# Attention with an FP4 feed-forward: VectorE's rounding of h cut into pieces among its maxima tiles, and GpSimd's restoring of h moved behind the maxima's parts

## The chip, the cores and the metric

One Trainium2 chip, one of its cores. The time is device microseconds (us) of one execution. The kernel before took 887.78 us (median of 3 runs, 886.66 to 890.0). The engines are called as the profile calls them: PE is TensorE (PEld its weight loads), DVE is VectorE, ACT is ScalarE, POOL is GpSimd, SP is SyncE with the DMA queue.

## What is computed

x is (4, 1024, 128) in float32. From one layernorm of x two branches start, and both are added to x.

```python
xn = layernorm(x)
# attention: 16 heads of 8
q, k, v = split(xn @ W_qkv.T + b_qkv)
att = softmax(q @ k.T / sqrt(8)) @ v            # per batch and head, 1024 x 1024
x1 = att @ W_out.T + b_out
# feed-forward, every operand rounded to FP4 in blocks of 16 along the last dimension
def fp4(t):                                     # t in blocks tb of 16
    scale = maximum(max(abs(tb)) / 6, 1e-12)
    return nearest(tb / scale, [0, .5, 1, 1.5, 2, 3, 4, 6]) * scale
gate, up = fp4(xn) @ fp4(w_gate).T, fp4(xn) @ fp4(w_up).T      # 352 columns
h = silu(gate) * up
x2 = fp4(h) @ fp4(w_down).T
return x + x1 + x2
```

"Rounding h" is fp4(h). It runs on chunks of 4 token tiles (128 partitions x 1408 elements, 88 blocks per partition), in seven operations: DVE takes the block maxima, the scale, its reciprocal and a slightly smaller copy of that; POOL multiplies h by it; DVE takes the power of two under each value ("binades") and makes an offset from it; POOL adds and subtracts the offset, which rounds, and multiplies by the scale ("restore").

## The kernel before, in words

**The front** (about 121 us) works on 8 chunks of 512 tokens: layernorm, q and k in bfloat16 parts sent to DRAM and read back as stacks, v, the feed-forward's gate and up products, and h = silu(gate) * up, written by DVE one tile of 352 columns at a time (`gate`, L604). h is not rounded there.

**The attention** is 16 groups, each one batch and 4 heads, in 16 steps of 128 keys by 512 queries each, with the two query halves one after the other. A step of PE (`group`, L1033) has two equal half-steps. A half-step is one *maxima tile* (two matmuls of 512 columns into one of the two buffers `mxbank`, L936), two score matmuls for ACT's exponentials (L965), and eight weighing matmuls of the step before (`weigh`, L998). The maxima tiles belong to the rows ahead: a softmax needs each row's maximum before its exponentials, so steps 4 to 11 of group G make the 16 maxima tiles of group G+1's first half, steps 12 to 15 the first 8 tiles of its second half, and steps 0 to 3 of the next group the other 8.

DVE reduces each tile of 1024 columns to one number per row (`maxima`, L647). PE may fill tile n only when DVE has read tile n-2, since there are two buffers:

```python
if s == 0:
    wait(pe, max_read, G * 32 + half * 16 + n - 1)
```

After 16 tiles DVE transposes the 16 maxima (`turn_maxima`, L655), POOL splits them into three bfloat16 parts (`max_parts`, L442, four short operations), SP sends these through DRAM into three rows of the query stack, and the scores of that half wait for them (`qrow_in`).

**The job steps** are steps 4 to 7 of each group: behind its two half-steps PE does one job of the feed-forward there. Steps 4 and 6 turn a tile of the rounded h (three transposes, L980), steps 5 and 7 multiply it with w_down (six matmuls, L983); ACT copies the result out (L830, L832), and POOL adds it to x (`add_ffn`). A group does two tiles, so a chunk of rounded h serves two groups, 2c and 2c+1.

**Where h is rounded before.** Nothing is planned at run time; each engine runs its list in order. On DVE, in `group` (L661), right behind `turn_maxima(G, 1)` and before the first maxima tile of the next group: in even groups up to 12 `scales_h` of chunk G/2+1 as four operations in a row (L210 to L216), in odd groups up to 13 `offset_h` as two in a row (L223, L226). So each of these stands at the beginning of the job steps. On POOL, in `group` (L458): `scale_h` in even groups, `round_h` (L414, L416) in odd ones ahead of `add_ffn`, `restore_h` behind `add_ffn` and ahead of `max_parts(G + 1, 0)`. Chunk 0 is rounded between the front and group 0: `scales_h(0)` on DVE before the first maxima tile, `offset_h(0)` after four tiles.

PE and ACT run groups 1 to 14 as a loop of seven passes of two groups, so PE branches back behind groups 2, 4, ..., 12. DVE and POOL have all groups written out.

Of the kernel before, what the change touches and what calls it, by code (L numbers as in the profile page):

```python
# [8 lines left out]
ALU = mybir.AluOpType  # L9
ACT = mybir.ActivationFunctionType  # L10
AX_X = mybir.AxisListType.X
# [5 lines left out]
FF = 352  # L17
BLOCK = 16
TILES = B * T // P
BT = T // P  # L20
# [31 lines left out]

WSTEPS, XSTEPS, HSTEPS = 4, 9, 4

# [16 lines left out]
def build(nc, x, wqkv, bqk_in, bv_in, wout, bout, wgate, wup, wdown, out):  # L71
# [10 lines left out]
    with ExitStack() as ctx:  # L82
# [295 lines left out]
        def _(pool):  # L378
# [79 lines left out]
            def group(G, par, last):  # L458
                if not last:
                    group_values(G + 1, 1 - par)  # L460
                max_parts(G, 1)
                add_bias(G)
                if G % 2 == 0 and G < GROUPS - 2:
                    scale_h(G // 2 + 1)
                if G % 2 == 1 and not last:
                    round_h(G // 2 + 1)
                add_ffn(G)
                if G % 2 == 1 and not last:
                    restore_h(G // 2 + 1)
                if not last:  # L470
                    max_parts(G + 1, 0)

            pool.wait_ge(vg_zero, 1)
            pool.wait_ge(v_ready, CHUNKS * CT)
            group_values(0, 0)
            scale_h(0)
            round_h(0)
# [7 lines left out]
        def _(dve):  # L485
# [114 lines left out]
            def gate(c, k):  # L600
# [4 lines left out]
                                        ALU.mult).then_inc(gated, 1)  # L605

            dve.wait_ge(b_in, 64)
            dve.wait_ge(init_ok, 1)
            for c in range(-1, CHUNKS):
                if c >= 0:  # L610
                    third_parts(c)
                if c + 1 < CHUNKS:
                    scales_x(c + 1)
                if c >= 0:
                    gate(c, 0)
                    gate(c, 1)
# [8 lines left out]
                else:  # L625
                    gate(c, 2)
                    gate(c, 3)

            def scales_h(c):

                at = c * HSTEPS + (WSTEPS + CHUNKS * XSTEPS)
                wait(dve, hq_ready, c)
                block_scales(dve, h_chunk(c), HB, amax_h, at, h_scales)

            def offset_h(c):

                dve.wait_ge(h_scaled, c + 1)
                binades(h_a, h_b).then_inc(quant_step, 1)
                dve.wait_ge(quant_step, c * HSTEPS + (WSTEPS + CHUNKS * XSTEPS + HSTEPS))
                round_offset(h_b).then_inc(h_binades, 1)  # L640

# [19 lines left out]
            def group(G, par, first, last):  # L661
                maxima(G, 1, 2 * (LEAD - BT), 16)
                turn_maxima(G, 1)
                if last:
                    reciprocals(G - 1, 1 - par)
                if not last:
                    if G % 2 == 0 and G < GROUPS - 2:
                        scales_h(G // 2 + 1)
                    if G % 2 == 1:
                        offset_h(G // 2 + 1)  # L670
                    maxima(G + 1, 0, 0, 16)
                    if not first:
                        reciprocals(G - 1, 1 - par)
                    turn_maxima(G + 1, 0)
                    maxima(G + 1, 1, 0, 2 * (LEAD - BT))

            scales_h(0)
            maxima(0, 0, 0, 4)
            offset_h(0)
            maxima(0, 0, 4, 16)  # L680
# [47 lines left out]
        def _(act):  # L728
# [59 lines left out]
            deviations(slice(0, 8), 0)  # L788
            act.wait_ge(b_in, 64)
            normalised(0)  # L790
            xn_turned(0)
            first_parts(0)
            normalised(1)
# [67 lines left out]
        def _(pe):  # L861
# [193 lines left out]

            pe.wait_ge(gated, CHUNKS * CT)
            pe.wait_ge(ones_in, 64)
            pe.wait_ge(stacks_in, 16 * STACK_DMAS)
            for k in range(LEAD):
                row_scores(0, 0, k // BT, k % BT)  # L1060
            group(0, 0, True, False, 1)
# [46 lines left out]
```

## Time and profile before

| | before |
|---|---|
| median of 3 runs | 887.78 us |
| the profiled execution | 887.41 us, of which the span is 885.6 us |
| PE, busy share of the span | 87% |
| DVE | 85% |
| ACT | 73% |
| POOL | 20% |
| the chain that ended last | PE 45%, DVE 42%, issue 6%, ACT 5% |
| mean granted clock of PE | 0.928 |

Busy is the time in which an engine has an instruction of work under way. The chain is followed back from the last instruction, at each step to what released it, so its shares say whose work set the end. A stretch between two transposes of DVE (L655) is a whole number of tiles, so the lengths of such stretches can be compared from group to group. Group G's transpose of its second half stands before its job steps, the transpose of group G+1's first half stands at the end of step 11, and the stretch between the two holds 16 maxima tiles, the job steps and, where there is one, the rounding of h. Groups 14 and 15 round nothing.

### The profile page before, as it was taken

What the parts mean: (1) busy time and instruction counts of PE and PEld (TensorE: products, weight loads), DVE (VectorE), ACT (ScalarE), POOL (GpSimd) and SP (SyncE); (2) the same over time, 40 slices, a digit from 0 to 9 for tenths busy, and PEclk for the clock granted to TensorE, in tenths of its full rate; (3) what the DMA queues carried; (4) which work ended last, traced back from release to release, by engine and by line L of the source; (5) the groups of instructions that cost most, each with busy time, mean ns of one, the idle gap of its engine ahead of it and who ended that gap; (6) DMA issues with size and microseconds to landing.
All of it is one profiled execution on the core that took longest, in us unless ns stands there. A gap on an engine that the chain in (4) does not pass through costs nothing.

```text
span 885.6 us, 19717 instructions
## 1 busy us (share of the span) xinstructions
PE 768.9 (87%) x6813; PEld 258.1 (29%) x6813; DVE 753.5 (85%) x869; ACT 645.1 (73%) x1246; POOL 176.6 (20%) x226
## 2 busy tenths in 40 slices
PE   2678768899987998889897989898989898999997
PEld 1345421223222222222222323232322232323243
DVE  7898979899997898879897998899879988999752
ACT  2565520698977897879796878788878877898963
POOL 5100023104220412032202320142005100510100
PEclk9699975799999999989998989999989989999998
DMA  5244422002112011110202020202020202020261
GB/s 140 69 130 170 147 91 38 3 16 51 45 22 48 21 35 33 32 36 16 52 16 52 16 52 14 52 18 52 15 52 17 51 15 53 16 52 17 68 176 48
DMA packets 53076, 45.37 MB, mean 51 GB/s; under 512 B 19920, under 2 KB 41824, under 8 KB 52960
## 3 DMA queue, kind: packets, MB, share of 16 engines
q1 hardware_dynamic: 52960, 43.84, 19.4%
q8 instruction: 70, 1.15, 0.6%
q14 instruction: 46, 0.38, 0.2%
HBM read 20.20 MB, written 23.58 MB: 49 GB/s over the span
## 4 chain that ended last, share of the span: by engine, by line
PE 45%; DVE 42%; issue 6%; ACT 5%; DMA 1%; SPq 0%; ACTq 0%; POOL 0%; POOLq 0%
DVE mx L647 30%; PE obank L998 17%; PE mxbank L936 15%; PE bank L983 4%; PE bank L965 3%; ACT probs L821 2%; ACT o_e L839 2%; PE mxbank L911 2%; PE mxbank L913 1%; DVE amax_h L210 1%; DVE late L578 1%; PE mxbank L1026 1%; PE bank L980 1%; DMA x_all<-in_x 1%; DVE late L226 1%
## 5 line engine op out<-in xcount | busy, mean ns | idle before, releaser
L647 DVE TENSOR_REDUCE mx<-mxbank 128x1 f32<-128x1024 f32 x512 | 591.7, 1214 | 76.9 <-PE mxbank L936 76.6
L821 ACT ACTIVATE probs<-bank 128x512 f32<-128x512 f32 x1024 | 548.2, 596 | 132.3 <-PE bank L965 114.8
L936 PE MATMUL mxbank<-kst,qst 48*128 48x512 bf16 x1024 | 328.8, 404 | 58.8 <-DVE mx L647 33.7
L998 PE MATMUL obank<-probs,v_g 128*32 128x256 f32 x4096 | 337.9, 403 | 12.8 <-ACT o_e L839 12.6
L965 PE MATMUL bank<-qst,kst 51*128 51x512 bf16 x1024 | 321.6, 394 | 0.0
L998 PEld LDWEIGHTS obank<-probs,v_g 128*32 128x32 f32 x4096 | 82.0, 109 | 224.5 <-issue 131.9
L936 PEld LDWEIGHTS mxbank<-kst,qst 48*128 48x128 bf16 x1024 | 61.3, 95 | 276.0 <-DVE mx L647 183.2
L965 PEld LDWEIGHTS bank<-qst,kst 51*128 51x128 bf16 x1024 | 67.2, 94 | 13.8 <-ACT probs L821 11.3
L448 POOL TENSOR_TENSOR mrow<-mxT,zero 128x32 bf16<-128x32 f32 x32 | 11.9, 372 | 275.5 <-DVE mxT L655 275.5
L440 POOL COPY v_g<-v_all 128x288 f32<-128x288 f32 x16 | 7.6, 472 | 247.7 <-PE obank L998 161.3
L983 PE MATMUL bank<-wdT,wguT 128*128 128x128 f32 (+1 forms) x192 | 34.0, 320 | 0.0
L786 ACT ACTIVATE probs<-mxbank 128x352 f32<-128x352 f32 x32 | 14.7, 460 | 26.3 <-PE mxbank L913 26.3
L435 POOL TENSOR_TENSOR x_all<-x_all,ffn 128x256 f32<-128x256 f32 x16 | 11.7, 730 | 104.6 <-ACT ffn L832 104.6
L983 PEld LDWEIGHTS bank<-wdT,wguT 128*128 128x128 f32 (+1 forms) x192 | 27.4, 215 | 15.6 <-ACT probs L821 15.6
L911 PE MATMUL mxbank<-wguT,late 128*128 128x352 f32 x64 | 28.4, 529 | 2.2 <-ACT late L780 2.2
L832 ACT ACTIVATE ffn<-bank 128x128 f32<-128x128 f32 x32 | 8.9, 277 | 26.2 <-PE bank L983 26.2
L604 DVE TENSOR_TENSOR h_all<-probs,mxbank 128x352 f32<-128x352 f32 x32 | 15.9, 515 | 13.6 <-ACT probs L786 13.6
L913 PE MATMUL mxbank<-wguT,late 128*128 128x352 f32 x64 | 26.5, 498 | 0.0
L414 POOL TENSOR_TENSOR late<-late 128x1408 f32<-128x1408 f32 x8 | 25.4, 3171 | 3.8 <-DVE late L226 3.8
L416 POOL TENSOR_TENSOR late<-late 128x1408 f32<-128x1408 f32 x8 | 25.4, 3173 | 0.6
L219 POOL TENSOR_TENSOR late<-h_all,amax_h 128x1408 f32<-128x1408 f32 x8 | 20.7, 2586 | 19.7 <-DVE amax_h L216 19.7
L839 ACT ACTIVATE o_e<-obank 128x512 f32<-128x512 f32 x32 | 19.3, 603 | 4.9 <-PE obank L998 4.9
(99 smaller groups left out, 451.2 us busy)
## 6 DMA issues: line engine op xcount, KB each, us to landing
stacks_dram<-qk_p SPq DMA_DIRECT2D x96, 128.0 KB
o_dram<-o_e SPq DMA_DIRECT2D x30, 256.0 KB, 2.1
qst<-stacks_dram SPq DMA_DIRECT2D x32, 192.0 KB, 3.7
kst<-stacks_dram SPq DMA_DIRECT2D x32, 192.0 KB, 4.5
x_all<-in_x SPq DMA_DIRECT2D x4, 512.0 KB, 5.9
out_y<-h_all SPq DMA_DIRECT2D x8, 256.0 KB, 2.4
rowmax_dram<-mrow SPq DMA_DIRECT2D x96, 8.0 KB
late<-o_dram SPq DMA_DIRECT2D x3, 512.0 KB, 5.3
```

Source lines behind the costliest of these rows:

```text
L219: return engine.tensor_tensor(blocks(dst), blocks(src), scale.unsqueeze(2).to_broadcast([P, n, BLOCK]), ALU.mult)
L414: nc.gpsimd.tensor_tensor(h_a, h_a, h_b, ALU.add).then_inc(h_step, 1)
L416: nc.gpsimd.tensor_tensor(h_a, h_a, h_b, ALU.subtract).then_inc(h_step, 1)
L647: nc.vector.tensor_reduce(mx[:, half, col:col + 1], mxbank[n % 2][:, :], AX_X, ALU.max).then_inc(max_read, 1)
L821: nc.scalar.activation(probs[:, slot(G, s), ORDER[j], :], bank[e % 3][:, :], ACT.Exp, scale=SCALE).then_inc(probs_ready, 1)
L839: nc.scalar.activation(o_e[:, half, :], obank[:, :], ACT.Copy).then_inc(o_evac, 1)
L911: nc.tensor.matmul(mxbank[k % 2][:, 0:FF], xqT[:, c % 2, k * P:(k + 1) * P], wguT[:, 0, 0:FF], start=True, stop=True)
L913: nc.tensor.matmul(mxbank[k % 2][:, 512:512 + FF], xqT[:, c % 2, k * P:(k + 1) * P], wguT[:, 1, 0:FF], start=True, stop=True).then_inc(gat ...
L936: m = nc.tensor.matmul(mxbank[n % 2][:, s * 512:(s + 1) * 512], qst[64 * p:64 * p + KROWS, par, half, i, t * P:(t + 1) * P], kst[64 * p:64 ...
L965: nc.tensor.matmul(bank[e % 3][:, :], kst[64 * p:64 * p + SROWS, par, st // CT, i, st % CT * P:(st % CT + 1) * P], qst[64 * p:64 * p + SRO ...
L983: m = nc.tensor.matmul(dst[:, 0:P], hqT[0:rows, j * P:(j + 1) * P], wdT[0:rows, j, :], start=(j == 0), stop=(j == 2))
L998: m = nc.tensor.matmul(obank[32 * k:32 * k + 32, cols], v_g[:, par, st, k, :], probs[:, slot(G, s), k, cols], start=(st == 0 and part == 0 ...
```

## The change

The rounding of a chunk on DVE is cut into four pieces for the even group and four for the odd one (`rounding_share`). Even: block maxima of the first half of the chunk, of the second half, scale and reciprocal, the smaller copy. Odd: binades of the first half, of the second, offset of the first half, of the second. Piece i stands between maxima tiles 2i and 2i+1 of the next group's first half, so one piece falls into each job step. The counts of `quant_step` follow (7 a chunk in place of 4). On POOL `restore_h` stands behind `max_parts(G + 1, 0)`.

For chunk 0 the even pieces stand in the front's last pass, between `third_parts(7)` and `gate(7, 0)`; the odd ones stand together behind the first four maxima tiles. POOL does `scale_h(0)` before `group_values(0, 0)`.

At PE's entry to the attention, the first maxima tile waits for the second to last tile of h in place of the last, and the wait for `ones_in` comes behind the leading tiles. ACT waits for the biases (`b_in`) behind the first chunk's layernorm and its turned copy in place of ahead of them.

```diff
--- before.py
+++ after.py
@@ -50,7 +50,7 @@
 HB = CT * FF // BLOCK
 
 
-WSTEPS, XSTEPS, HSTEPS = 4, 9, 4
+WSTEPS, XSTEPS, HSTEPS = 4, 9, 7
 
 
 FIRST_JOB, JOBS = 4, 4
@@ -465,15 +465,15 @@
                 if G % 2 == 1 and not last:
                     round_h(G // 2 + 1)
                 add_ffn(G)
+                if not last:
+                    max_parts(G + 1, 0)
                 if G % 2 == 1 and not last:
                     restore_h(G // 2 + 1)
-                if not last:
-                    max_parts(G + 1, 0)
+            scale_h(0)
             pool.wait_ge(vg_zero, 1)
             pool.wait_ge(v_ready, CHUNKS * CT)
             group_values(0, 0)
-            scale_h(0)
             round_h(0)
             restore_h(0)
             max_parts(0, 0)
@@ -604,6 +604,61 @@
                 nc.vector.tensor_tensor(h_all[:, at:at + FF], silu[:, k, :], mxbank[k % 2][:, 512:512 + FF],
                                         ALU.mult).then_inc(gated, 1)
 
+            HALF = CT * FF // 2
+            def h_steps(c):
+                return WSTEPS + CHUNKS * XSTEPS + c * HSTEPS
+            def amax_part(c, n):
+                wait(dve, hq_ready, c)
+                src = h_all[:, c * 2 * HALF + n * HALF:c * 2 * HALF + (n + 1) * HALF]
+                nc.vector.tensor_reduce(amax_h[:, 0, n * (HB // 2):(n + 1) * (HB // 2)], blocks(src), AX_X, ALU.max,
+                                        apply_absolute_value=True).then_inc(quant_step, 1)
+            def scale_and_inverse(c):
+                am, sc, r0 = (amax_h[:, i, :] for i in range(3))
+                dve.wait_ge(quant_step, h_steps(c) + 2)
+                nc.vector.tensor_scalar(sc, am, 1.0 / 6.0, 1e-12, ALU.mult, ALU.max).then_inc(quant_step, 1)
+                dve.wait_ge(quant_step, h_steps(c) + 3)
+                nc.vector.reciprocal(r0, sc).then_inc(quant_step, 1)
+            def shrink_inverse(c):
+                dve.wait_ge(quant_step, h_steps(c) + 4)
+                nc.vector.tensor_scalar(amax_h[:, 3, :], amax_h[:, 2, :], 1.0 - 2.0 ** -23, None,
+                                        ALU.mult).then_inc(h_scales, 1)
+            def binades_part(c, n):
+                dve.wait_ge(h_scaled, c + 1)
+                these = slice(n * HALF, (n + 1) * HALF)
+                binades(h_a[:, these], h_b[:, these]).then_inc(quant_step, 1)
+            def offset_part(c, n):
+                dve.wait_ge(quant_step, h_steps(c) + 6 + n)
+                these = slice(n * HALF, (n + 1) * HALF)
+                s = round_offset(h_b[:, these])
+                s.then_inc(quant_step if n == 0 else h_binades, 1)
+            def rounding_share(G, i):
+                c = G // 2 + 1
+                if G % 2 == 0:
+                    if i < 2:
+                        amax_part(c, i)
+                    elif i == 2:
+                        scale_and_inverse(c)
+                    else:
+                        shrink_inverse(c)
+                elif i < 2:
+                    binades_part(c, i)
+                else:
+                    offset_part(c, i - 2)
             dve.wait_ge(b_in, 64)
             dve.wait_ge(init_ok, 1)
             for c in range(-1, CHUNKS):
@@ -611,6 +666,9 @@
                     third_parts(c)
                 if c + 1 < CHUNKS:
                     scales_x(c + 1)
+                if c == CHUNKS - 1:
+                    for i in range(4):
+                        rounding_share(-2, i)
                 if c >= 0:
                     gate(c, 0)
                     gate(c, 1)
@@ -626,19 +684,6 @@
                     gate(c, 2)
                     gate(c, 3)
 
-            def scales_h(c):
-                at = c * HSTEPS + (WSTEPS + CHUNKS * XSTEPS)
-                wait(dve, hq_ready, c)
-                block_scales(dve, h_chunk(c), HB, amax_h, at, h_scales)
-            def offset_h(c):
-                dve.wait_ge(h_scaled, c + 1)
-                binades(h_a, h_b).then_inc(quant_step, 1)
-                dve.wait_ge(quant_step, c * HSTEPS + (WSTEPS + CHUNKS * XSTEPS + HSTEPS))
-                round_offset(h_b).then_inc(h_binades, 1)
             def maxima(G, half, lo, hi):
 
                 for n in range(lo, hi):
@@ -664,19 +709,20 @@
                 if last:
                     reciprocals(G - 1, 1 - par)
                 if not last:
-                    if G % 2 == 0 and G < GROUPS - 2:
-                        scales_h(G // 2 + 1)
-                    if G % 2 == 1:
-                        offset_h(G // 2 + 1)
-                    maxima(G + 1, 0, 0, 16)
+                    for i in range(4):
+                        maxima(G + 1, 0, 2 * i, 2 * i + 1)
+                        if G < GROUPS - 2:
+                            rounding_share(G, i)
+                        maxima(G + 1, 0, 2 * i + 1, 2 * i + 2)
+                    maxima(G + 1, 0, 8, 16)
                     if not first:
                         reciprocals(G - 1, 1 - par)
                     turn_maxima(G + 1, 0)
                     maxima(G + 1, 1, 0, 2 * (LEAD - BT))
 
-            scales_h(0)
             maxima(0, 0, 0, 4)
-            offset_h(0)
+            for i in range(4):
+                rounding_share(-1, i)
             maxima(0, 0, 4, 16)
             turn_maxima(0, 0)
             maxima(0, 1, 0, 2 * (LEAD - BT))
@@ -786,9 +832,9 @@
                 nc.scalar.activation(silu[:, k, :], mxbank[k % 2][:, 0:FF], ACT.Silu).then_inc(silu_ready, 1)
 
             deviations(slice(0, 8), 0)
-            act.wait_ge(b_in, 64)
             normalised(0)
             xn_turned(0)
+            act.wait_ge(b_in, 64)
             first_parts(0)
             normalised(1)
             deviations(slice(8, TILES), 1)
@@ -1053,11 +1099,13 @@
                     for part in range(2):
                         weigh(G, par, STEPS - 1, part)
 
-            pe.wait_ge(gated, CHUNKS * CT)
-            pe.wait_ge(ones_in, 64)
             pe.wait_ge(stacks_in, 16 * STACK_DMAS)
             for k in range(LEAD):
-                row_scores(0, 0, k // BT, k % BT)
+                for part in range(4):
+                    if k == 0 and part % 2 == 0:
+                        pe.wait_ge(gated, CHUNKS * CT - 1 + part // 2)
+                    row_scores(0, 0, k // BT, k % BT, (part,))
+            pe.wait_ge(ones_in, 64)
             group(0, 0, True, False, 1)
             with pe.Fori(0, (GROUPS - 2) // 2) as j:
                 group(j * 2 + 1, 1, False, False, j + 1)
```

## Rows read from the trace of the kernel before

**Rows 1.** Page, part 4: shares of the span, by line, of the chain that ended last

```profile
DVE mx L647 30%; PE obank L998 17%; PE mxbank L936 15%; PE bank L983 4%; PE bank L965 3%; ACT probs L821 2%; ACT o_e L839 2%; PE mxbank L911 2%; PE mxbank L913 1%; DVE amax_h L210 1%; DVE late L578 1%; PE mxbank L1026 1%; PE bank L980 1%; DMA x_all<-in_x 1%; DVE late L226 1%
```

**Rows 2.** Stretches between transposes: length, busy PE, PEld, DVE, ACT, POOL, PEclk, DMA, GB/s

```profile
794.07:815.10 21.03, 20.61 (x218) 6.62 (x210) 18.92 (x19) 18.91 (x39) 2.41 (x6) 1.00 0.06 17
...
209.05:231.49 22.44, 20.79 (x218) 6.86 (x210) 20.52 (x21) 19.04 (x39) 12.40 (x9) 1.00 0.06 16
sum 157.03, PE 145.44 PEld 48.00 DVE 143.65 ACT 133.21 POOL 86.83; mean PE 20.78 PEld 6.86 DVE 20.52 ACT 19.03 POOL 12.40
...
250.25:274.00 23.75, 20.77 (x218) 6.86 (x210) 21.77 (x22) 19.02 (x39) 4.98 (x7) 1.00 0.05 15
340.04:365.30 25.26, 22.28 (x218) 7.40 (x210) 21.88 (x23) 19.07 (x39) 4.98 (x7) 0.93 0.05 14
sum 177.43, PE 156.69 PEld 51.36 DVE 152.83 ACT 133.60 POOL 34.90; mean PE 22.39 PEld 7.34 DVE 21.83 ACT 19.09 POOL 4.99
...
549.02:571.74 22.72, 19.54 (x196) 5.13 (x192) 18.60 (x19) 17.45 (x34) 1.45 (x5) 0.92 0.22 52
sum 144.25, PE 120.67 PEld 30.99 DVE 111.53 ACT 104.69 POOL 8.68; mean PE 20.11 PEld 5.16 DVE 18.59 ACT 17.45 POOL 1.45
```

**Rows 3.** Timeline of DVE in group 14: start, us, engine, line, operation, idle before

```profile
794.20 4.66 DVE L647 TENSOR_REDUCE mx<-mxbank 128x1 f32<-128x1024 f32 x4
799.59 2.35 DVE L647 TENSOR_REDUCE mx<-mxbank 128x1 f32<-128x1024 f32 x2 [0.72 <-PE mxbank L936]
805.36 3.48 DVE L647 TENSOR_REDUCE mx<-mxbank 128x1 f32<-128x1024 f32 x3 [0.72 <-PE mxbank L936]
```

**Rows 4.** Timeline of PE in the same stretch of group 14

```profile
795.39 0.55 PE L980 MATMUL bank<-ident,hq 128*128 128x128 f32 x3
795.87 0.39 PE L936 MATMUL mxbank<-kst,qst 48*128 48x512 bf16 x1
798.08 0.94 PE L983 MATMUL bank<-wdT,wguT 128*128 128x128 f32 x6
798.95 0.39 PE L936 MATMUL mxbank<-kst,qst 48*128 48x512 bf16 x1
```

**Rows 5.** Timeline of DVE at the front's end

```profile
116.52 0.52 DVE L604 TENSOR_TENSOR h_all<-probs,mxbank 128x352 f32<-128x352 f32 x1 [2.54 <-ACT probs L786]
121.17 1.61 DVE L210 TENSOR_REDUCE amax_h<-h_all 128x88 f32<-128x1408 f32 x1
122.82 0.20 DVE L212 TENSOR_SCALAR amax_h<-amax_h 128x88 f32<-128x88 f32 x1
123.79 0.20 DVE L216 TENSOR_SCALAR amax_h<-amax_h 128x88 f32<-128x88 f32 x1
123.92 4.70 DVE L647 TENSOR_REDUCE mx<-mxbank 128x1 f32<-128x1024 f32 x4
```

**Rows 6.** Groups by shape: line, operands, count, busy us, mean ns of one

```profile
L210 DVE TENSOR_REDUCE amax_h<-h_all 128x88 f32<-128x1408 f32 x8 | 12.6, 1581 | 0.0
L210 DVE TENSOR_REDUCE amax<-late 128x32 f32<-128x512 f32 x8 | 5.4, 675 | 0.0
L223 DVE TENSOR_SCALAR late<-late 128x1408 int32<-128x1408 int32 x8 | 6.8, 854 | 0.0
L223 DVE TENSOR_SCALAR probs<-probs 128x512 int32<-128x512 int32 x8 | 3.4, 426 | 0.3
```

**Rows 7.** Timeline of POOL in groups 14 and 5

```profile
795.54 0.73 POOL L426 TENSOR_TENSOR x_all<-x_all,bout_b 128x256 f32<-128x256 f32 x1
...
396.91 3.17 POOL L416 TENSOR_TENSOR late<-late 128x1408 f32<-128x1408 f32 x1
413.01 0.25 POOL L448 TENSOR_TENSOR mrow<-mxT,zero 128x32 bf16<-128x32 f32 x1 [6.87 <-DVE mxT L655]
```

**Rows 8.** Timeline of DVE in group 4

```profile
341.79 0.51 DVE L212 TENSOR_SCALAR amax_h<-amax_h 128x88 f32<-128x88 f32 x1
```

**Rows 9.** Timeline of ACT at the front's beginning

```profile
25.18 0.22 ACT L744 ACTIVATE std<-varE 128x24 f32<-128x24 f32 x1 [1.81 <-DVE varE L505]
```

## The prediction

> **What bounds the kernel now.** I read the page's chain of waits first [rows 1]. It is a relay between DVE's reduction of maxima tiles (line 647) and PE's three kinds of matmul (936, 965, 998). Neither alone is the bound: with two buffers, whichever is late holds up the other. So busy shares say little, and I compared stretches of equal work: from the transpose after a group's second half to the next one, that is 16 maxima tiles with the four job steps [rows 2]. Group 14, which rounds nothing, takes 21.03 us. The odd groups, which have the offset of h, take 22.44 us, and seven of them 157.03. The even groups, which have the scales of h, take 23.75 to 26.48 us, and seven of them 177.43. Seven times 21.03 is 147.2. So the rounding costs 9.8 us in the odd groups and 30.2 in the even ones. Together 40.0 us could go, if its DVE work lay wholly beside other work.
>
> The rows of group 14 show whether there is such cover [rows 3]. DVE waits for PE three times within the job steps, two of these 0.72 us, and is busy for 18.92 of the 21.03 us [rows 2]. The reason is on PE [rows 4]: two half-steps take 798.08 - 795.87 = 2.21 us, 1.105 each, and a job 0.48 us (three transposes) or 0.87 us (six matmuls) more. A tile on DVE takes 1.13 us (two in 2.35, less the slower start). Without jobs the two are even; the jobs make PE the later one by 2 x (0.48 + 0.87) = 2.7 us in four steps. Before, the DVE work for h stands ahead of all of that: PE has two buffers' head start, then stands, and the time lost in front is not won back by the idle time behind.
>
> The even groups lose more than their DVE work. With PE's granted clock at 1.00 such a group took 23.75 us, in group 4 with 0.93 it took 25.26 [rows 2]: PE's long wait is followed by a stretch at the lower of its two levels. The odd groups wait too and stay at 1.00.
>
> **The even groups after the change.** The pieces, from rows of the operations themselves: the reduction of 1408 elements takes 1581 ns, of 512 elements 675 [rows 6], so 1.01 ns per element; 704 elements come to 0.87 us, less the overlap of 0.07 of neighbours in the timeline: 0.80. Scale and reciprocal took 123.79 - 122.82 = 0.97 us, I take 1.0; the last copy 0.20 [rows 5], with its wait 0.24. Together 2.84.
>
> Now the order, in us from the transpose at 794.07, where group 14 starts the first tile at 0.13 and PE fills tile 2 at 1.80 [rows 3, 4]. A tile can be reduced 0.64 us after its fill began (fill 8 would be at 10.65, tile 8 starts at 11.29). A fill waits for the tile two before, and 0.1 us for the news of it.
> - Tile 0 ends at 1.26, piece 0 at 2.06, tile 1 at 3.19. PE is ready for fill 3 at 2.91 and gets it at 3.29: 0.38 lost.
> - Tile 2 ends at 4.32, piece 1 at 5.12, tile 3 at 6.25. Fill 5 would be at 6.37 and tile 3 is free by then: nothing more lost.
> - Tile 4 ends at 7.38, piece 2 at 8.38, tile 5 at 9.51. Fill 7 would be at 9.06 and comes at 9.61: 0.55 more.
> - Tile 6 ends at 10.64, piece 3 at 10.88, tile 7 at 12.01; tile 8 is filled for 12.22 in place of 11.29.
>
> So an even group is 0.93 us longer than group 14: of 2.84 us 1.91 hides behind PE's jobs. PE's waits are 0.4 and 0.55 us, shorter than what the odd groups have now at clock 1.00, so I leave the clock up. Seven groups cost 6.5 us and the gain is 30.2 - 6.5 = 23.7. The bounds are 0 (all hidden) and 2.72 us a group, what the old block cost with the clock kept.
>
> **The odd groups after the change.** 1408 elements take 854 ns, 512 take 426 [rows 6]; 704 come to 0.52, less overlap 0.46, with the offset's half about the same: four pieces of 0.47. By the same list fill 3 comes 0.05 late and nothing else does. But piece 0 falls between 1.26 and 1.73 us behind the transpose, and POOL then ends its maxima's parts and starts adding the bias (795.54, which is 1.47, for 0.73 us) [rows 7]. Such an operation on DVE, next to POOL's bias, took 0.51 us in place of 0.20 [rows 8, 5]. I take 0.1, since piece 0 should come first. So 0.15 a group, 1.1 in all, and a gain of 9.8 - 1.1 = 8.7. The bounds are 0 and the rival below.
>
> The Trainium skill says in "SBUF — State Buffer", section "Who interferes with whom", that VectorE's two-port modes and GpSimd take one port pair as an exclusive lock, that whoever issues first keeps it for its whole instruction, and that a reduction never takes it. The 0.51 us agree. By that rule the even groups' reductions are safe; the odd groups' piece 0 is a matter of who is first.
>
> **POOL's order.** In odd groups rounding now starts at about 9.9 us behind the transpose: two operations of 3.17 us [rows 7] end it at 16.4, adding the feed-forward 0.73 later at 17.1, and the maxima it must split are there at 21.1. Before, POOL sat idle for 6.87 us there [rows 7]; now some 4 remain, so this costs nothing. Restoring comes behind and is first needed at the next group's job steps, some 18 us later. Without that cover, each us of lateness would hold up the rows SP sends to the next scores. SP's and PE's lists keep their order within the groups.
>
> **Between front and groups.** The scales of chunk 0 took 121.17 to 123.92, 2.75 us, ahead of the first maxima tile [rows 5]. Now they stand where DVE idles for 2.54 us ahead of `gate(7, 0)` [rows 5]; the rest of 0.3 is caught up, since the later gates wait for ACT too. PE may fill its first tile before the last gate, so DVE goes on at once. The four odd pieces there cost 0.15 more than two operations. Gain 2.6; bounds 0 and 2.75. The moved waits (`b_in` on ACT, `ones_in` on PE) I cost at nothing: ACT's next bound is its wait for DVE's variances at 25.18 [rows 9], whatever it does earlier.
>
> **Sum.** 23.7 + 8.7 + 2.6 = 35.0 us off the profiled execution's 887.41 (span 885.6 and 1.8 around it; 0.4 below the median of the runs): 852.4 us.
>
> **Rivals.**
> - *POOL's bias goes first in odd groups.* Piece 0 then ends at 2.67, tile 1 at 3.80, and fill 3 comes at 3.90, 0.99 late, which stays to tile 8. That is 0.84 more than I took, seven times: 858.3. For it: rows 8. Against it: piece 0 is ready 0.2 us before the bias starts.
> - *PE's clock falls in even groups all the same*, costing as between groups 4 and 2 (1.51 us) each: 863.0. For it: six of seven fall now. Against it: the long wait is gone.
> - *The stretch at PE's loop branch changes.* Six even groups end in a branch; the stretches behind sum to 144.25, the shortest is 22.72 [rows 2]. All like the shortest: 7.9 less, 844.5. As much the other way: 860. Nothing in the change acts on it but the time at which PE arrives.
> - *The pieces don't hide*, so the change only spreads them: 2.84 and 1.88 us a group in full, 25.5 more, 877.9; with the clock falling as well, 888.5, no change. Against it: the idle time of rows 3.
> - *Slower: short pauses in every job step pull PE's clock down.* Each group has now two or three waits on DVE amid its jobs. If these brought PE to the lower level (half speed) for the whole of its 8 half-steps and jobs (8.84 + 2.7 = 11.5 us), a group would lose up to 11.5 us, 14 groups 161, and the time would be 1013. It passes the old time from the fourth group on (35.0 / 11.5 = 3.04). Against it: the odd groups, with one wait, ran at 1.00. The Trainium skill, "TensorE: Matmul & The Clock Gate", section "HAM oscillation — how this bites in real kernels", warns of TensorE swinging between two clocks when it pauses often; the even groups' 0.93 agrees that pauses matter, and no row here has short pauses alone.
>
> **Chances.** Forecast 0.61, its own range 846 to 859. Bias first 0.10, clock in even groups 0.10, the branch 0.10, pieces not hidden 0.05 (0.02 of it with the clock), slower 0.04. The range for 8 in 10 runs from 843 (the branch at its shortest) to 866 (the clock falling, with part of the bias). Half a per cent, 4.4 us, is what a measurement can tell from no change here: faster 0.94, the same 0.02, slower 0.04.
>
> **What would show it.** Even stretches between the transposes near 22.0 us with PEclk 1.00, odd ones near 21.2; DVE's idle time in the job steps nearly gone; POOL's wait ahead of the parts of group G+1 still some 4 us in odd groups; the first maxima tile of the kernel near 121.3. It would be wrong if even stretches stayed above 23.5, if line 442's parts started late behind line 416, or if the stretches after the branch grew by what the others shrank.

## The result, and the profile after

The changed kernel takes 854.48 us (median of 4 runs, 850.68 to 869.33), the kernel before 888.09 us beside it (886.66 to 890.0): a ratio of 0.9605 [0.9554, 0.9656]. The 869.33 is one of the executions, of old and new kernels alike, that run some 2% longer at a lower granted clock, and ratios here and below leave them out. The forecast was 852.4 us, in a range of 843 to 866. The profiled execution of the changed kernel took 858.06 us (span 856.3), that of before 887.41: 29.35 us less.

The chain of waits, by line, answers to [rows 1]. DVE's maxima tiles keep their 30%. DVE's rounding of h is down to one part of 1%, and it stands in the front (line 616).

```profile
DVE mx L692 30%; PE obank L1044 19%; PE mxbank L982 16%; PE bank L1011 3%; PE bank L1029 3%; ACT probs L867 2%; ACT o_e L885 2%; PE mxbank L957 2%; DVE amax_h L616 1%; PE mxbank L959 1%; DVE late L578 1%; PE mxbank L1072 1%; PE bank L1026 1%; DMA x_all<-in_x 1%; DVE v_all L596 1%
```

The stretches between transposes answer to [rows 2], with the same columns (length; busy PE, PEld, DVE, ACT, POOL; PEclk; DMA share; GB/s): an odd group and the sum of seven, an even one and the sum of seven, then two of the six stretches behind PE's loop branch and their sum.

```profile
204.41:225.54 21.13, 20.71 (x218) 6.75 (x210) 20.48 (x22) 18.97 (x39) 9.05 (x8) 1.00 0.06 17
...
sum 147.98, PE 145.02 PEld 47.27 DVE 143.38 ACT 132.88 POOL 63.33; mean PE 20.72 PEld 6.75 DVE 20.48 ACT 18.98 POOL 9.05
...
244.31:266.15 21.84, 20.90 (x218) 6.91 (x210) 21.11 (x24) 19.04 (x39) 4.96 (x7) 1.00 0.06 16
...
sum 152.59, PE 146.03 PEld 47.92 DVE 147.56 ACT 133.32 POOL 34.73; mean PE 20.86 PEld 6.85 DVE 21.08 ACT 19.05 POOL 4.96
...
266.15:289.75 23.60, 20.47 (x196) 5.20 (x192) 18.60 (x18) 17.45 (x34) 1.46 (x5) 0.86 0.21 50
525.22:550.88 25.66, 21.77 (x196) 5.25 (x192) 18.69 (x18) 17.46 (x34) 1.46 (x5) 0.80 0.20 46
...
sum 150.05, PE 127.42 PEld 31.34 DVE 111.87 ACT 104.81 POOL 8.73; mean PE 21.24 PEld 5.22 DVE 18.64 ACT 17.47 POOL 1.45
```

So the 29.35 us are: even groups 177.43 - 152.59 = 24.84; odd groups 157.03 - 147.98 = 9.05; the way to the first transpose 144.39 - 143.02 = 1.37; given back, 150.05 - 144.25 = 5.80 behind the branch and 0.17 in the first half after the front (20.94 to 21.11). That sums to 29.29. All 14 rounding groups now run at PEclk 1.00.

DVE's timeline of the changed kernel, beside [rows 3] and [rows 5]: the last pass of the front, an odd group, an even group.

```profile
114.10 1.29 DVE L586 TENSOR_TENSOR qk_p<-late,qk_p 128x512 bf16<-128x512 f32 x2
115.31 1.68 DVE L616 TENSOR_REDUCE amax_h<-h_all 128x44 f32<-128x704 f32 x2
...
122.36 4.61 DVE L692 TENSOR_REDUCE mx<-mxbank 128x1 f32<-128x1024 f32 x4
...
205.64 0.52 DVE L223 TENSOR_SCALAR late<-late 128x704 int32<-128x704 int32 x1
...
245.54 0.88 DVE L616 TENSOR_REDUCE amax_h<-h_all 128x44 f32<-128x704 f32 x1
246.33 2.35 DVE L692 TENSOR_REDUCE mx<-mxbank 128x1 f32<-128x1024 f32 x2
...
251.65 0.20 DVE L623 TENSOR_SCALAR amax_h<-amax_h 128x88 f32<-128x88 f32 x1
...
252.50 2.29 DVE L692 TENSOR_REDUCE mx<-mxbank 128x1 f32<-128x1024 f32 x2
...
256.41 3.49 DVE L692 TENSOR_REDUCE mx<-mxbank 128x1 f32<-128x1024 f32 x3 [0.37 <-PE mxbank L982]
```

In the even group, DVE now goes from tile to piece to tile without a wait until tile 8 (256.41, which is 12.10 behind the transpose; the forecast had 12.22). From the start of a piece to the next start on DVE the four take 0.79, 0.80, 0.85 and 0.11 us, 2.55 in all (the forecast had 2.84). PE's timeline shows what that costs it: two short waits, each shown with the job that follows its half-step, and, behind the branch, a stop that waits for nothing the profile shows.

```profile
247.60 0.39 PE L982 MATMUL mxbank<-kst,qst 48*128 48x512 bf16 x1 [0.32 <-DVE mx L692]
...
248.79 0.94 PE L1029 MATMUL bank<-wdT,wguT 128*128 128x128 f32 x6
...
253.72 0.39 PE L982 MATMUL mxbank<-kst,qst 48*128 48x512 bf16 x1 [0.20 <-DVE mx L692]
...
254.90 0.93 PE L1029 MATMUL bank<-wdT,wguT 128*128 128x128 f32 x6
...
277.39 0.60 PE L982 MATMUL mxbank<-kst,qst 48*128 48x512 bf16 x1 [3.05 <-issue]
```

POOL, beside [rows 7]: the last of the maxima's parts takes longer beside DVE's piece, and the wait ahead of the next group's parts is still 4.19 us.

```profile
205.69 0.57 POOL L455 TENSOR_TENSOR mrow<-mrem,mrow 128x32 bf16<-128x32 f32 x1
...
225.78 0.25 POOL L448 TENSOR_TENSOR mrow<-mxT,zero 128x32 bf16<-128x32 f32 x1 [4.19 <-DVE mxT L700]
```

### The profile page after: what moved, and what is told of

Its sections match the earlier page's. It is cut to its first block, busy times and chain, and to the rows that moved or that the text cites. A ratio compares the mean times of both kernels' runs of the same rounds, so it can differ in the third digit from the quotient of the medians.

```text
span 856.3 us, 19742 instructions
## 1 busy us (share of the span) xinstructions
PE 763.4 (89%) x6813; PEld 253.6 (30%) x6813; DVE 748.9 (87%) x893; ACT 644.6 (75%) x1246; POOL 170.6 (20%) x226
## 4 chain that ended last, share of the span: by engine, by line
PE 46%; DVE 41%; issue 6%; ACT 5%; DMA 1%; SPq 0%; ACTq 0%; POOL 0%; POOLq 0%
DVE mx L692 30%; PE obank L1044 19%; PE mxbank L982 16%; PE bank L1011 3%; PE bank L1029 3%; ACT probs L867 2%; ACT o_e L885 2%; PE mxbank L957 2%; DVE amax_h L616 1%; PE mxbank L959 1%; DVE late L578 1%; PE mxbank L1072 1%; PE bank L1026 1%; DMA x_all<-in_x 1%; DVE v_all L596 1%
## 5 line engine op out<-in xcount | busy, mean ns | idle before, releaser
L982 PE MATMUL mxbank<-kst,qst 48*128 48x512 bf16 x1024 | 328.9, 403 | 34.1 <-issue 22.1
L448 POOL TENSOR_TENSOR mrow<-mxT,zero 128x32 bf16<-128x32 f32 x32 | 8.1, 252 | 252.5 <-DVE mxT L700 252.5
L1029 PE MATMUL bank<-wdT,wguT 128*128 128x128 f32 (+1 forms) x192 | 29.9, 292 | 0.0
L1029 PEld LDWEIGHTS bank<-wdT,wguT 128*128 128x128 f32 (+1 forms) x192 | 23.8, 190 | 13.2 <-ACT probs L867 13.2
L219 POOL TENSOR_TENSOR hq<-late,amax_h 128x1408 f32<-128x1408 f32 x8 | 20.7, 2592 | 0.1
```

Of the source, the lines that this page charges most:

```text
L219: return engine.tensor_tensor(blocks(dst), blocks(src), scale.unsqueeze(2).to_broadcast([P, n, BLOCK]), ALU.mult)
L982: m = nc.tensor.matmul(mxbank[n % 2][:, s * 512:(s + 1) * 512], qst[64 * p:64 * p + KROWS, par, half, i, t * P:(t + 1) * P], kst[64 * p:64 ...
L1029: m = nc.tensor.matmul(dst[:, 0:P], hqT[0:rows, j * P:(j + 1) * P], wdT[0:rows, j, :], start=(j == 0), stop=(j == 2))
```

## Experiments

**The changed kernel again (r1).** No edit.

> The changed kernel once more, as the measure for the three others. Theory (VectorE's pieces hide in the waits that the job steps leave): even stretches 21.84 us, odd ones 21.14 as in its first profile, since nothing in them varies; the time itself 850 to 858 us, and what differs between runs lies in the six stretches behind TensorE's loop branch (150.1 us in the first profile, 144.3 before the change). Rival (the stretches with the pieces vary too): even and odd stretches differ by more than 0.1 us from the first profile.

855.29 us (852.95 to 857.77), ratio 0.9627 [0.9597, 0.9658]. Even groups 152.62, odd ones 147.98: to 0.03 us the same. The six stretches behind the branch took 145.04 in place of 150.05. So what was given back there belongs to the one profiled execution, not to the change.

**Even pieces in a row (r2), odd pieces in a row (r3).** All four pieces of the even, or of the odd, groups stand ahead of the first maxima tile, as the rounding did before.

```diff
+                    if G < GROUPS - 2 and G % 2 == 0:      # r3: == 1
+                        for i in range(4):
+                            rounding_share(G, i)
                     for i in range(4):
                         maxima(G + 1, 0, 2 * i, 2 * i + 1)
-                        if G < GROUPS - 2:
+                        if G < GROUPS - 2 and G % 2 == 1:  # r3: == 0
                             rounding_share(G, i)
                         maxima(G + 1, 0, 2 * i + 1, 2 * i + 2)
```

> Even groups: the four pieces stand in a row ahead of the first maxima tile again, odd groups spread. Theory (cover): even stretches back to 24 to 26 us, TensorE's clock under 1.00 in most of them, odd ones 21.14; 19 to 25 us slower than the changed kernel. Rival (the gain came from elsewhere: the entry, GpSimd's order): even stretches stay near 22, the time within 5 us of the changed kernel.

> Odd groups: the four pieces in a row ahead of the first maxima tile, even groups spread. Theory (cover): odd stretches 22.4 to 22.6 us at clock 1.00, even ones 21.84; 9 to 10 us slower than the changed kernel. Rival: within 3 us of it.

r2: 876.42 us, ratio 0.985 [0.9823, 0.9877], 21 above r1. Its even stretches, the longest and the sum of seven:

```profile
514.05:540.78 26.73, 23.74 (x218) 7.51 (x210) 21.98 (x23) 19.11 (x39) 4.99 (x7) 0.87 0.05 13
...
sum 178.79, PE 158.02 PEld 50.49 DVE 153.08 ACT 133.68 POOL 34.93; mean PE 22.57 PEld 7.21 DVE 21.87 ACT 19.10 POOL 4.99
```

The whole gain of the even groups is gone (178.79 against 177.43 before), though the pieces are still four: it came from their places, not from their size. PE waits 2.51 to 2.56 us for DVE ahead of its third tile, and in six of the seven stretches the clock falls (the first stays at 1.00, in 23.47 us). One of these waits:

```profile
250.93 0.39 PE L985 MATMUL mxbank<-kst,qst 48*128 48x512 bf16 x1 [2.56 <-DVE mx L692]
```

r3: 875.35 us (869.91 to 878.54), ratio 0.9869 [0.9844, 0.9894], 20 above r1. Its odd stretches, two and the sum:

```profile
204.11:226.86 22.75, 20.77 (x218) 6.86 (x210) 20.82 (x23) 19.03 (x39) 9.52 (x8) 1.00 0.06 16
292.20:317.92 25.72, 23.74 (x218) 7.51 (x210) 21.00 (x22) 19.11 (x39) 9.49 (x8) 0.87 0.05 14
...
sum 166.72, PE 152.86 PEld 48.88 DVE 146.23 ACT 133.36 POOL 66.57; mean PE 21.84 PEld 6.98 DVE 20.89 ACT 19.05 POOL 9.51
```

And PE's timeline in the second of them:

```profile
295.63 0.39 PE L985 MATMUL mxbank<-kst,qst 48*128 48x512 bf16 x1 [1.56 <-DVE mx L692]
...
297.28 0.60 PE L985 MATMUL mxbank<-kst,qst 48*128 48x512 bf16 x1
```

The cost was twice what was expected. Four halves in a row cost DVE 0.3 us more than two wholes, so PE waits 1.56 us in place of the 1.23 in the odd groups of before. With 1.23 the clock stayed up in all seven; with 1.56 it fell in four: the matmul at 295.63 still takes 0.39 us, the one at 297.28 already 0.60. Three stretches at 1.00 have 22.75, three at 0.93 have 24.25, the one at 0.87 has 25.72: each step down costs 1.5 us.

**Even pieces behind the jobs (r4).** The pieces stand in the same way between tiles 8 to 15, where PE has no jobs. POOL scales h behind the next maxima's parts.

```diff
-                    maxima(G + 1, 0, 8, 16)
+                    for i in range(4):
+                        maxima(G + 1, 0, 8 + 2 * i, 8 + 2 * i + 1)
+                        if late_share:          # even groups
+                            rounding_share(G, i)
+                        maxima(G + 1, 0, 8 + 2 * i + 1, 8 + 2 * i + 2)
```

> Even groups: the four pieces spread as widely, but among maxima tiles 8 to 15, whose steps have no jobs; GpSimd scales behind the maxima's parts so that these aren't held up. Theory (cover by the jobs): the pieces' 2.84 us are paid but for some 0.3, even stretches 23.3 to 23.8 us at clock 1.00, 10 to 14 us slower than the changed kernel. Rival (spreading alone does it, wherever, because no long wait of TensorE is left and its clock stays up): even stretches at or under 22.2, within 3 us of the changed kernel.

861.35 us (860.16 to 867.14), ratio 0.9701 [0.9656, 0.9745]. An even stretch, and the sum:

```profile
245.15:268.25 23.10, 21.38 (x220) 7.40 (x214) 21.28 (x23) 19.23 (x39) 2.40 (x6) 1.00 0.05 15
...
sum 161.60, PE 149.23 PEld 50.82 DVE 148.81 ACT 134.77 POOL 16.83; mean PE 21.32 PEld 7.26 DVE 21.26 ACT 19.25 POOL 2.40
```

DVE's timeline has both waits of 0.72 us of group 14 [rows 3] back, and the first piece stands behind them, at 257.58:

```profile
250.67 2.36 DVE L692 TENSOR_REDUCE mx<-mxbank 128x1 f32<-128x1024 f32 x2 [0.72 <-PE mxbank L987]
...
256.44 1.23 DVE L692 TENSOR_REDUCE mx<-mxbank 128x1 f32<-128x1024 f32 x1 [0.72 <-PE mxbank L987]
```

Here PE's waits for DVE are 0.63 to 0.75 us long, it keeps its clock, but 23.10 - 21.03 = 2.07 of the pieces' 2.55 us are paid. That is less than was expected (23.10 against 23.3 to 23.8; 6.1 us above r1 by the medians, 9.0 in the even stretches, against 10 to 14), so some 0.5 us a group hide there too. The rival is right on the clock and wrong on the cover. This parts the gain of the even groups in two: 177.43 - 161.60 = 15.8 us come from spreading the work at all, most of it the clock (seven times 23.75, the stretch of before at 1.00, would be 11.2 below 177.43), and 161.60 - 152.59 = 9.0 from spreading it among PE's jobs.

**Restoring h ahead of the parts (r7).** POOL's order as it was before, the rest changed.

```diff
-                if not last:
-                    max_parts(G + 1, 0)
                 if G % 2 == 1 and not last:
                     restore_h(G // 2 + 1)
+                if not last:
+                    max_parts(G + 1, 0)
```

> GpSimd restores h ahead of the maxima's parts as before the change, the rest as changed. Theory (GpSimd has some 4 us to spare there): its wait ahead of the parts shrinks from about 4 to about 1.3 us, the stretches stay at 21.14 and 21.84 us, no change within 3 us of the changed kernel. Rival (the move is needed since rounding now ends late): the parts start late, TensorE waits for the rows at the next group's first step, odd or following stretches grow by 1 us or more, 7 us and more in all.

The profiled execution took 849.96 us, the other 867.85; even groups 152.57, odd ones 147.97, as in r1. POOL's timeline:

```profile
311.14 0.25 POOL L448 TENSOR_TENSOR mrow<-mxT,zero 128x32 bf16<-128x32 f32 x1 [1.65 <-DVE mxT L700]
```

Restoring (2.59 us from 306.90) fits ahead of the parts with 1.65 us to spare, so moving it neither gained nor cost.

**Loops written out (r5, r10 the changed kernel; r6 the kernel before).** PE's and ACT's loop over pairs of groups is written out, so PE takes no branch.

```diff
-            with pe.Fori(0, (GROUPS - 2) // 2) as j:
+            for j in range((GROUPS - 2) // 2):
```

> The changed kernel with the loop of TensorE and of ScalarE over groups 1 to 14 written out (SyncE keeps its loop). Theory (the stretches behind TensorE's branch cost some 24.2 to 25.0 us in place of 18.76 because instructions have to be fetched after the jump and TensorE's clock is low afterwards, and they alone make the runs differ): these six stretches become 18.8 us, even 21.84 and odd 21.14 stay, 815 to 822 us, runs within 2 us of each other. Rival (instructions come no faster in a straight line, the waits only move): stretches of 18.8 become longer elsewhere, the time within 5 us of the changed kernel.

> The kernel before with the same two loops written out: with the branch gone, the distance to the changed kernel written out is the change alone. Theory: 24.8 us (even) plus 9.1 (odd) plus some 1.4 (entry) slower than that one, 33 to 37 us, so 849 to 858 us. Rival (part of the measured gain was the branch stretches' chance): the distance is under 30 us.

> The changed kernel with the two loops written out once more, beside r9 on the same chip: 815 to 818 us, even stretches 21.68 us, odd 20.99, those behind the former branch 18.53, and the part behind the last transpose some 52 us (70 us in r5's profile, where TensorE's granted clock was 0.50 for 35 us). Rival (writing out the loops itself brings the low clock at the end): 65 us and more behind the last transpose again.

r5: 816.56 us, ratio 0.9169 [0.9135, 0.9204]. Its profiled execution took 834.98 us, 69.97 of them behind the last transpose, so r10 repeats it: 816.15 us, ratio 0.9183 [0.9148, 0.9218], with 51.93 us there. r11 below, which keeps the loop, has 68.62 us there, so writing out isn't what makes that part long: the rival fell. The stretches behind the former branch, in r10:

```profile
265.34:283.87 18.53, 18.03 (x196) 4.47 (x192) 18.31 (x19) 17.61 (x33) 1.45 (x5) 1.00 0.28 62
...
sum 111.17, PE 108.17 PEld 26.84 DVE 109.88 ACT 105.67 POOL 8.68; mean PE 18.03 PEld 4.47 DVE 18.31 ACT 17.61 POOL 1.45
```

All six take 18.53 (18.52 once) in place of 23.6 to 25.7. r6: 848.33 us, ratio 0.9519 [0.948, 0.9558]. The change is thus worth 848.33 - 816.56 = 31.8 us without the branch: 172.19 - 151.65 = 20.5 in even groups, 155.93 - 146.91 = 9.0 in odd ones, 145.41 - 143.16 = 2.3 on the way to the first transpose. That is less than was expected and more than the rival said, and the reason is in r6's even stretches and, in each, PE's third tile:

```profile
250.61:276.78 26.17, 23.26 (x218) 7.18 (x210) 21.97 (x22) 19.29 (x39) 4.99 (x7) 0.87 0.04 13
336.12:359.72 23.60, 20.69 (x218) 6.43 (x210) 21.78 (x23) 19.28 (x39) 5.00 (x7) 1.00 0.05 15
...
sum 172.19, PE 151.88 PEld 47.75 DVE 152.59 ACT 134.87 POOL 34.96; mean PE 21.70 PEld 6.82 DVE 21.80 ACT 19.27 POOL 4.99
```

```profile
255.05 0.60 PE L936 MATMUL mxbank<-kst,qst 48*128 48x512 bf16 x1 [2.56 <-DVE mx L647]
...
340.55 0.39 PE L936 MATMUL mxbank<-kst,qst 48*128 48x512 bf16 x1 [2.56 <-DVE mx L647]
```

In both, PE waits 2.56 us for DVE; the clock falls in one (0.60 us a matmul) and stays in the other (0.39). Four of seven fell, in before six. So that part of the old kernel's cost varies with equal waits, and the change removes it. Whether the clock falls more rarely without the branch, one profile of r6 doesn't show.

**The old wait for the biases (r8), the old entry (r11).** r8 puts ACT's wait for `b_in` back. r11 puts the whole entry back: the scales of chunk 0 ahead of the first maxima tile, POOL's and PE's order, and that wait.

```diff
-                if c == CHUNKS - 1:
-                    for i in range(4):
-                        rounding_share(-2, i)
...
+            for i in range(4):
+                rounding_share(-2, i)
             maxima(0, 0, 0, 4)
```

> ScalarE waits for the biases ahead of the first chunk again, the rest as changed. Theory (starting TensorE earlier makes its next wait for the weights longer, 2.5 in place of 1.0 us, and a second of the front's passes falls into the lower clock): of the seven spaces between passes one is 12.5 us as before the change, not two, and the first maxima tile starts 1.5 us sooner. Rival (the slow passes come from elsewhere): two passes of 12.5 us as in all five profiles of the changed front.

> The changed kernel with the entry of before: chunk 0's scales ahead of the first maxima tile, GpSimd's order and the waits of TensorE and ScalarE there as before. Theory (the wait ahead of the last pass's first gate is 2.54 us only when TensorE's clock is low in that pass and 1.31 at full clock, so the scales in front of it hide by half): from the start of line 586 in the last pass to the first maxima tile 9.6 us at full clock or 11.2 at the lower, against 8.3 in the changed kernel, so the entry is worth 1.3 us at full clock. Rival (worth the 2.6 us that were predicted, in any pass): 10.9 us at full clock.

r8: 850.0 us, ratio 0.9549 [0.9498, 0.9599]. Among its passes of 10.77 us (from one start of line 586 to the next) it still has two of 12.47, which the moved wait was to explain: that theory fell. Such a pass holds a dip, a short stretch with PE's clock at its lower level; two or three dips are in every profile, of the old and the new kernel, in passes that differ from run to run. The dip can also fall on the last pass, and that was the key to the entry. It did so in the profile of before, from which the forecast was read, and not in those of the changed kernel and of r6. Windows over 2 us of that pass, in this order (PEclk is the third column from the right):

```profile
114.70:116.70 2.00, 2.00 (x5) 1.25 (x4) 0.18 (x1) 0.46 (x1) 0.00 (x0) 0.50 0.50 150
...
116.10:118.10 2.00, 1.26 (x5) 0.48 (x3) 1.90 (x5) 0.93 (x2) 0.00 (x0) 1.00 0.51 154
...
117.34:119.34 2.00, 1.98 (x8) 1.03 (x7) 0.73 (x2) 0.93 (x2) 0.00 (x0) 1.00 0.52 156
```

In r8 the dip is there too, and DVE's timeline goes on like this:

```profile
115.34:117.34 2.00, 2.00 (x5) 1.18 (x4) 1.90 (x5) 0.47 (x1) 0.00 (x0) 0.50 0.52 156
```

```profile
113.34 1.29 DVE L586 TENSOR_TENSOR qk_p<-late,qk_p 128x512 bf16<-128x512 f32 x2
...
121.82 2.35 DVE L692 TENSOR_REDUCE mx<-mxbank 128x1 f32<-128x1024 f32 x2
```

From line 586 to the first maxima tile it is 8.48 us, against 122.36 - 114.10 = 8.26 in the changed kernel at full clock: with the new entry the dip costs 0.2. r11 (872.15 us in the profiled execution, 857.8 in the other) has the dip and the old entry:

```profile
115.00:118.00 3.00, 3.00 (x6) 1.69 (x5) 0.52 (x1) 0.46 (x1) 0.00 (x0) 0.52 0.48 152
```

```profile
113.23 1.28 DVE L586 TENSOR_TENSOR qk_p<-late,qk_p 128x512 bf16<-128x512 f32 x2
...
124.50 2.35 DVE L689 TENSOR_REDUCE mx<-mxbank 128x1 f32<-128x1024 f32 x2
```

That is 11.27, as in before (123.92 - 112.70 = 11.22). The old entry at full clock is in r6:

```profile
115.34 1.29 DVE L586 TENSOR_TENSOR qk_p<-late,qk_p 128x512 bf16<-128x512 f32 x2
117.95 0.52 DVE L604 TENSOR_TENSOR h_all<-probs,mxbank 128x352 f32<-128x352 f32 x1 [1.31 <-ACT probs L786]
...
124.93 1.22 DVE L647 TENSOR_REDUCE mx<-mxbank 128x1 f32<-128x1024 f32 x1
```

There DVE idles 1.31 us in place of 2.54 [rows 5], and the way is 9.59. So the new entry is worth 11.22 - 8.48 = 2.7 us with the dip, and 9.59 - 8.26 = 1.3 without.

**Pieces where PE is late (r9), and between the gates (r12).** r9 is r5 with the even pieces ahead of tiles 4, 6, 8 and 11, the tiles for which DVE waits in group 14. Tiles 4, 6 and 8 are those that PE fills behind its second, third and fourth job. r12 is r9 with the scales of chunk 0 one by one between the gates of the last pass.

```diff
+                        for i, tile in enumerate((4, 6, 8, 11)):
+                            maxima(G + 1, 0, at, tile)
+                            rounding_share(G, i)
+                            at = tile
...
+                    if c == CHUNKS - 1:
+                        rounding_share(-2, 1)
                     gate(c, 2)
+                    if c == CHUNKS - 1:
+                        rounding_share(-2, 2)
                     gate(c, 3)
```

> Loops of TensorE and ScalarE written out, and the even groups' pieces moved to stand right ahead of the maxima tiles for which VectorE waits in group 14 (4, 6, 8 and 11), odd groups as changed. Theory (a piece costs only what it overhangs the wait it stands in, beyond the half microsecond by which TensorE has to spare): by the list of starts and ends tile 8 is 0.47 us late, of which TensorE passes on 0.13, and tile 11 0.2 us: even stretches 21.1 to 21.2 us in place of 21.68, 3 to 4 us faster than r10. Rival (with 2.6 us of pieces against 2.1 us of waits nothing more can be hidden, the order doesn't matter): even stretches stay within 0.15 us of 21.68, the time within 1 us.

> As r9, and chunk 0's scales spread in the last pass of the front too: a piece ahead of gate 0, of gate 2 and of gate 3, the last copy behind gate 3, where VectorE waits 1.31, 0.92 and 0.66 us at full clock. Theory: from line 586 to the first maxima tile 7.2 to 7.5 us in place of 8.3 to 8.5, the whole 1 us faster than r9, 809 to 812 us. Rival (the gates' chain through ScalarE and TensorE is delayed by any piece): 8.3 us or more, no faster than r9.

r9: 812.02 us, ratio 0.9127 [0.9092, 0.9162], 4.1 below r10 by the medians. An even stretch, and the sum:

```profile
243.56:264.62 21.06, 20.77 (x220) 6.48 (x214) 21.02 (x23) 19.25 (x39) 4.95 (x7) 1.00 0.06 16
...
sum 147.34, PE 145.27 PEld 45.29 DVE 147.02 ACT 134.68 POOL 34.63; mean PE 20.75 PEld 6.47 DVE 21.00 ACT 19.24 POOL 4.95
```

DVE is busy for 21.02 of 21.06 us: its waits are used up. Group 14 takes 20.95 there, so the 2.55 us of rounding cost 0.11, against 21.68 - 20.95 = 0.73 in r10. The even stretches give 151.65 - 147.34 = 4.3 us, so the rival fell.

r12: 809.43 us (808.55 to 811.52), ratio 0.9096 [0.9074, 0.9117], the shortest of all. DVE's timeline of the last pass:

```profile
114.78 1.28 DVE L586 TENSOR_TENSOR qk_p<-late,qk_p 128x512 bf16<-128x512 f32 x2
...
121.77 2.35 DVE L697 TENSOR_REDUCE mx<-mxbank 128x1 f32<-128x1024 f32 x2
```

The way is 6.99 us, at full clock, in place of 8.24 in r9; 7.2 to 7.5 were expected. The intervals of the two ratios overlap; the 1.25 us are shown by the stretch, not by the totals.

## Why the prediction was right

**Sum.** 35.0 us were forecast. The medians differ by 33.6, r1 and the kernel beside it by 34.4; the profiled pair differs by 29.35, since its run of the changed kernel was dear behind the branch. Without the branch the pair's terms are 24.84 + 9.05 + 1.37 = 35.26. That this is so near to 35.0 is luck: the groups gave 1.5 more than forecast and the entry 1.2 less.

**Even groups: right, with one term too large and one left out.** 21.84 against the forecast's 21.96, and 24.84 us against 23.7. Fill 3 came at 247.60, which is 3.29 behind the transpose and exactly as forecast: 0.38 lost. Fill 7 came at 253.72, at 9.41 in place of 9.61, and lost 0.26 in place of 0.55, mostly because scale and reciprocal came to 252.50 - 251.65 = 0.85 in place of 1.0. Left out was that a half-step which starts with such a wait is longer: 248.79 - 247.60 = 1.19 and 254.90 - 253.72 = 1.18 in place of 1.105 [rows 4], 0.17 in all; why, stays open. Together 0.81 against the forecast's 0.93, so the two errors partly cancel. r4 shows the cover (9.0 us), and r2 that most clocks fall again when the long wait is back: both halves of the argument hold. The 30.2 us from which the gain was reckoned hold six falls of the clock; with four, in the kernels with the loops written out (r6 against r10), the change gives 20.5.

**Odd groups: right in the time, by luck in one term.** 21.13 to 21.15 against 21.18, 9.05 us against 8.7. Of the 0.15 forecast, 0.1 was for a collision of piece 0 with POOL, which DVE never paid. The 0.11 measured are fill 3, which came 0.03 late (207.35), and the longer half-step behind it (1.18 us, to 208.53). Piece 0 came first, so the rival "bias first" fell: DVE's piece took its 0.52 (205.64), and it was POOL that paid, 0.57 in place of 0.25 (205.69). The Trainium skill, "SBUF — State Buffer", "Who interferes with whom", has it that whichever of the two engines issues first keeps the shared ports for its instruction; the trace agrees with 0.57 us here, as it did with 0.51 the other way round.

**POOL: right.** Some 4 us of wait were forecast, 4.19 measured; r7 shows that nothing hangs on the order.

**The entry: mis-sized as a rule, right for the pass it was read from.** 2.6 us were forecast. The step took the 2.54 us of idle time as a property of the code. They belong to a pass with a dip of PE's clock; like for like the gain there is 2.7, without a dip 1.3, in both cases less what the odd pieces cost. In the profiled pair the way to the first transpose shrank by 1.37: 11.22 - 8.26 = 2.96 in the last pass, less 1.40 since that pass began later (114.10 against 112.70: one more dip lay in the passes ahead), less 0.19 for the odd pieces in a row (0.15 forecast). The first maxima tile thus came at 122.36 and not at 121.3. r8 puts only the `b_in` wait back and shows that the dips don't come from moving it; what the moved waits are worth is not shown.

**The branch: the rival's effect, not by the change.** 5.80 us were lost there in the pair, as the rival allowed. In the other seven profiles of kernels with the changed code and the loop these six stretches sum to 142.2 to 145.6, before to 144.25, so the 5.80 belong to that one execution. PE's stops of "issue" sum to 21.8 us before and 22.1 after; what differs is the clock behind them (0.80 to 0.86 after; 0.86 to 0.93 before, 0.92 in its shortest [rows 2]).

**The other rivals fell.** The clock stayed at 1.00 in all even groups; the pieces do hide; waits of 0.2 to 0.4 us in the job steps didn't pull the clock down.

## What to carry to other kernels

When a relay of two engines with two buffers has side work on one engine, cut the work into pieces and put each ahead of a tile for which that engine waits anyway: here 2.55 us then cost 0.11, against 0.73 with one piece in each job step (0.81 with PE's loop kept), 2.07 with the pieces where there are no jobs, and 2.4 to 5.7 in a row. An idle time read from one profile is only worth what it is at the clock of that stretch; look at the granted clock beside it, and at a second profile, before counting on it. A profile's stretches of equal work, side by side, name what is left: here the six behind a loop's branch, 33.9 us in all.

## What the runs showed of the hardware

- PE's clock and waits for DVE: behind two waits of 0.63 to 0.75 us it stayed up in all 7 even groups of r4; behind 1.23 us it stayed up in all 14 odd groups of before and r6; behind 1.56 us it fell in 4 of 7 (r3); behind some 2.5 us in 6 of 7 (before), 6 of 7 (r2) and 4 of 7 (r6). What decides whether it falls behind an equal wait, these runs don't show.
- A jump of PE's loop costs a stop of 2.7 to 4.7 us and then a lower clock: 22.3 to 25.7 us a stretch against 18.53. Writing the loop out took 854.5 to 816.2 us: 145.1 (the mean of eight profiles) - 111.2 = 33.9 there, 2.0 in the rounding groups (152.59 + 147.98 against 151.65 + 146.91), and 1.8 in the other halves. The Trainium skill, "Runtime: NRT & Kernel Launch", "Instruction fetch mechanics", says that instructions are fetched ahead in sequence only, and that a taken branch to a place outside what is loaded has to fetch before it goes on. The stops of "issue" agree; that they are such a fetch no row here shows.
- Each profile has two or three dips of PE's clock in the front's passes, 1.7 us each (12.47 against 10.77). What sets their places stays open.
